# Tile 0's cell chain in halves of 256 tokens, two norms shared by two engines

## The chip, the cores and the metric

The program runs on one core of one Trainium2 chip. A core has TensorE (matmuls, PE in the profile; its weight loads are PEld), VectorE (DVE), ScalarE (ACT), GpSimd (POOL) and SyncE (SP, which only issues transfers here). The engines run their own instruction streams and meet at semaphores. The metric is the device time of one execution in microseconds; lower is better.

## The reference

The input is x of shape 2 x 2048 x 128: 4096 tokens of 128 numbers. Four blocks follow one another, each as x = layernorm(x + block(x)), without learned scale:

```python
x = _layernorm(x + linear_attention(x))          # 16 heads, chunks of 128 tokens
x = _layernorm(x + int8_linear(x))               # x quantised by ONE scale over all tokens
x = _layernorm(x + lstm(x))                      # below
x = _layernorm(x + moe(x))                       # 8 experts, the 2 best, and a shared one
```

The third block is the one that the change touches:

```python
f, i, o, z = split(x @ W.T + b);  f, i, o = sigmoid(...);  z = tanh(z)
c = f * c + i * z                 # along the 2048 tokens of each sequence
h = o * tanh(layer_norm(c) * ln_w + ln_b)
```

The scale of the quantisation needs the largest value of the whole output of the attention. So no tile can go on to the second block before all 4096 tokens have been through the first.

## The kernel before

The tokens are cut into eight tiles of 512 (NT = 8, TILE = 512), each of four groups of 128 (SUB = 4, P = 128). The first phase runs the attention over all tiles. Then, from about 185 us on, a passage that the code calls `ramp` (L244) takes tile 0 through the blocks two and three, with tile 1 behind it, and reaches tile 0's mixture of experts. After that `moe_tile` runs eight times: TensorE does the matmuls of tile t, and between its blocks stand the steps of `recur` (blocks two and three up to the cell) for tile t + 2 and of `emit` (from the cell's norm to the routing weights) for tile t + 1.

Every engine has its own `ramp`, `recur`, `emit` and `quantise`. The steps are numbered, and `ramp` writes out by hand in which order an engine meets them; an engine that has nothing to do in a step passes it by. Engines execute strictly in that order, so a wait in one step holds up all later steps of its engine. For tile 0 the chain is:

- Steps 15, 17, 19, 21 of `recur`: TensorE makes the four gates f, i, z, o (`product3`, three matmuls each: high and low parts of the operands), each in a PSUM bank of its own for tile 0 (pb[4], pb[0], pb[1], pb[2]; `gate_bank`).
- Steps 16, 18, 20, 22: ACT takes the tanh of each (L620, L625, L629, L635). POOL makes f_gate from tanh_f (L966).
- Step 20: DVE makes iz from tanh_i and tanh_z (L1310). Step 21: DVE's scan gives the cell (L1318), and the last column goes to `carry` (L1327).
- Step 24: TensorE turns the cell, four transposes of 128 x 128 into the bank ps_cell (pb[6]); every transpose goes through the helper at L1558. DVE takes the statistics (L1261), aggregates them (L1265) and adds the epsilon (L1270).
- POOL raises to the power -0.5 (L942), DVE makes the shift (L1275), and for tile 0 DVE alone norms the four groups into c_norm (`norm`, L1279). For other tiles ACT does the norms (`layer_norm`, L587).
- `emit` 3: TensorE turns c_norm into ps_b (pb[7]). `emit` 4: ACT takes its tanh with the learned scale (L655). `emit` 7: DVE makes h2 (L1352) and y_lstm (L1356).
- `emit` 9, 10: TensorE turns y_lstm, DVE takes statistics; POOL, DVE: power and shift; `emit` 13: DVE alone norms four groups into x3 (L1279). `emit` 15 to 17: TensorE turns x3, ACT rounds it (x3T_hi, L667), DVE takes the rest (x3T_lo, L1370). The first hidden block of the experts (`up(0, 0, 0)`) needs both.

For tile 1 the same passage holds, in between: the norm of x2 (ACT, L587), the quantised tile 2 (`quantise`: DVE xs L1339, ACT xqT L642), x2T_hi, x2T and x2T_lo (ACT L611, L616; DVE L1304), and tile 1's gates.

Where TensorE has nothing to do in the ramp, `keep_busy` (L1757) issues matmuls whose result nobody reads, as many as the table FILL says for the step; a key (t, step) is a step of `recur` for tile t, ("out", step) one of `emit` for tile 0. They go into a bank that is free. In the profile they are L1760, with w_hi and wT_hi as operands.

Order of the ramp around the change (`first`: recur of tile 0, `second`: recur of tile 1, `rounded`: quantise, `out`: emit of tile 0):

```python
first(20, 21, 22, 24)
rounded(2, 7); second(9, 10); rounded(2, 8); first(25); rounded(2, 9)
out(0); second(12, 13); out(3, 4); second(15, 16)
out(7, 9); second(17, 18); out(10, 11, 13, 14); second(19)
out(15, 16, 17); up_first(); second(20, 21, 22); out(18.5, 19)
```

## Time and profile before

| | |
|---|---|
| time, median of 3 runs | 542.87 us (542.49 to 543.17) |
| the profiled execution | 542.71 us, its span 541.0 us |
| TensorE busy | 492.3 us (91% of the span) |
| DVE busy | 400.4 us (74%) |
| ACT busy | 323.8 us (60%) |
| POOL busy | 304.4 us (56%) |
| mean granted clock of TensorE | 0.977 of full speed |

The profile is of one execution. Times in it are microseconds from the start of the span; durations are those of single instructions or of groups in a row. The span is what lies between the first and the last instruction; the execution's own time is 1.7 us longer. TensorE's matmuls overlap: those of 512 columns take 0.39 us each and follow one another at 0.23 us, at full clock. In a row, "x4" means four instructions merged, and "[0.56 <-PE bank L1558]" means that the engine was idle for 0.56 us and that the instruction named ended the wait. "bank" is a PSUM bank (buffer numbers are left out), "bank0to" one of the banks 0 to 3; "cell", "iz", "h" and "x" stand for cell2, iz2, h2 and x2 or x3.

### The profile page before, as it was taken

What the parts mean: (1) busy time and instruction counts of PE and PEld (TensorE: products, weight loads), DVE (VectorE), ACT (ScalarE), POOL (GpSimd) and SP (SyncE); (2) the same over time, 40 slices, a digit from 0 to 9 for tenths busy, and PEclk for the clock granted to TensorE, in tenths of its full rate; (3) what the DMA queues carried; (4) which work ended last, traced back from release to release, by engine and by line L of the source; (5) the groups of instructions that cost most, each with busy time, mean ns of one, the idle gap of its engine ahead of it and who ended that gap; (6) DMA issues with size and microseconds to landing.
All of it is one profiled execution on the core that took longest, in us unless ns stands there. A gap on an engine that the chain in (4) does not pass through costs nothing. (4 is left out here: it accounts for less than half of the span.)

```text
span 541.0 us, 12686 instructions
## 1 busy us (share of the span) xinstructions
PE 492.3 (91%) x4293; PEld 396.5 (73%) x4293; DVE 400.4 (74%) x1110; ACT 323.8 (60%) x712; POOL 304.4 (56%) x411
## 2 busy tenths in 40 slices
PE   4899999999999697879999999999999999999994
PEld 3788888888887565666777777777777777777783
DVE  3376587686696776867877977977977886878685
ACT  4564765765763334357667667658658657666653
POOL 8444464463463214166576576676676676557563
PEclk9699999999999889989999999999999999999998
DMA  5610000000000000000000000000000000000001
GB/s 146 152 34 1 22 22 3 22 22 3 2 4 2 1 1 2 1 1 0 2 0 3 19 1 1 21 1 2 19 2 1 21 0 2 21 1 1 21 0 40
DMA packets 15078, 8.37 MB, mean 15 GB/s; under 512 B 1603, under 2 KB 15014, under 8 KB 15014
## 3 DMA queue, kind: packets, MB, share of 16 engines
q1 hardware_dynamic: 15014, 7.56, 5.3%
q8 instruction: 34, 0.56, 0.4%
q14 instruction: 30, 0.25, 0.2%
HBM read 5.46 MB, written 2.10 MB: 14 GB/s over the span
## 5 line engine op out<-in xcount | busy, mean ns | idle before, releaser
L993 POOL TENSOR_TENSOR hid_lo<-hid,hid_hi 128x512 fp32r<-128x512 f32 (+1 forms) x111 | 143.6, 1295 | 99.0 <-ACT hid_hi L699 94.9
L1440 DVE TENSOR_TENSOR gu<-bank0to,w_bc 128x512 f32<-128x512 f32 x88 | 60.7, 689 | 32.9 <-PE bank0to L1566 31.2
L1562 PE MATMUL bank0to<-x3T_hi,w_hi 128*128 128x512 f32 (+1 forms) x192 | 79.0, 411 | 0.0
L1566 PE MATMUL bank0to<-x3T_lo,w_hi 128*128 128x512 f32 (+1 forms) x192 | 76.3, 398 | 0.0
L1563 PE MATMUL bank0to<-x3T_hi,w_lo 128*128 128x512 f32 (+1 forms) x192 | 76.2, 397 | 0.0
L699 ACT ACTIVATE hid_hi<-hid 128x512 fp32r<-128x512 f32 (+1 forms) x112 | 69.9, 624 | 7.4 <-DVE hid L1448 6.1
L1102 DVE TENSOR_TENSOR scores<-bank0to,causal_half 128x768 f32<-128x768 f32 x32 | 30.6, 957 | 45.9 <-PE bank0to L1633 45.7
L1444 DVE TENSOR_TENSOR hid<-gu,bank0to 128x512 f32<-128x512 f32 x64 | 44.0, 688 | 20.4 <-ACT bank0to L688 18.7
L688 ACT ACTIVATE bank0to<-bank0to 128x512 f32<-128x512 f32 x64 | 37.6, 587 | 30.1 <-PE bank0to L1566 30.0
L1562 PE MATMUL bank<-hid_hi,w_hi 128*128 128x512 f32 (+1 forms) x112 | 45.0, 402 | 0.0
L1566 PE MATMUL bank<-hid_lo,w_hi 128*128 128x512 f32 (+1 forms) x112 | 44.4, 397 | 0.1
L1563 PE MATMUL bank<-hid_hi,w_lo 128*128 128x512 f32 (+1 forms) x112 | 44.5, 397 | 0.0
L1566 PEld LDWEIGHTS bank0to<-x3T_lo,w_hi 128*128 128x128 f32 (+1 forms) x192 | 36.1, 188 | 9.2 <-DVE x3T_lo L1370 0.3
L515 ACT ACTIVATE v_own<-v_tok 32x128 f32<-32x128 f32 x128 | 40.5, 316 | 3.0
L1563 PEld LDWEIGHTS bank0to<-x3T_hi,w_lo 128*128 128x128 f32 (+1 forms) x192 | 36.2, 189 | 7.4
L1562 PEld LDWEIGHTS bank0to<-x3T_hi,w_hi 128*128 128x128 f32 (+1 forms) x192 | 36.1, 188 | 7.3
L1633 PE MATMUL bank0to<-qT,k_heads 32*128 32x64 f32 (+1 forms) x1024 | 36.2, 277 | 0.0
L1633 PEld LDWEIGHTS bank0to<-qT,k_heads 32*128 32x128 f32 x1024 | 32.6, 190 | 4.4 <-issue 1.3
L952 POOL TENSOR_TENSOR rstd<-var_eps,minus_half 128x4 f32<-128x4 f32 x27 | 30.4, 1127 | 4.0
L1675 PE MATMUL bank<-scores,v_own 128*36 128x64 f32 (+1 forms) x1024 | 30.0, 213 | 0.0
L1675 PEld LDWEIGHTS bank<-scores,v_own 128*36 128x36 f32 x1024 | 26.4, 117 | 4.7 <-issue 0.3
L863 POOL TENSOR_SCALAR a_var<-a_mv 128x4 f32<-128x4 f32 x7 | 1.4, 195 | 46.7 <-DVE a_mv L1156 46.7
(240 smaller groups left out, 1187.0 us busy)
## 6 DMA issues: line engine op xcount, KB each, us to landing
x_cur<-in_L_attn_x_dram SPq DMA_DIRECT2D x8, 256.0 KB, 2.8
out_dram<-x SPq DMA_DIRECT2D x7, 256.0 KB, 2.3
w_ff<-in_L_ffn_W_dram SPq DMA_DIRECT2D x2, 704.0 KB, 5.8
w_ff<-in_L_ffn_W_dram SPq DMA_DIRECT2D x8, 88.0 KB, 5.2
w_ff<-in_L_ffn_Ws_dram SPq DMA_DIRECT2D x2, 176.0 KB, 6.1
w_nat<-in_L_attn_W_dram SPq DMA_DIRECT2D x1, 256.0 KB, 3.5
out_dram<-x SPq DMA_DIRECT2D x2, 128.0 KB, 1.8
w_raw<-in_L_ffn_weight_int_dram SPq DMA_DIRECT2D x1, 128.0 KB, 4.3
```

Source lines behind the costliest of these rows:

```text
L515: nc.scalar.activation(v_own[p][32 * r:32 * r + 32, :, QUADS * b:QUADS * (b + 1), r, 0:D], v_tok[p][32 * b:32 * b + 32, :, r::4, 0:D], ACT ...
L688: nc.scalar.activation(ps_g[j % 3][:], ps_g[j % 3][:], ACT.Silu).then_inc(s["silu_ready"], 1)
L699: nc.scalar.activation(hid_hi[b][0:m], hid[b][0:m], ACT.Copy).then_inc(s["hi_ready"], 1)
L993: nc.gpsimd.tensor_tensor(hid_lo[b][0:m], hid[b][0:m], hid_hi[b][0:m].bitcast(F32), ALU.subtract)\
L1102: nc.vector.tensor_tensor(scores[:], ps_scores, causal_half[:].unsqueeze(1).to_broadcast([P, QUADS, SCORES]), ALU.mult).then_inc(s["masked ...
L1440: nc.vector.tensor_tensor(gu[j % 2][:], ps_u[j % 2][:], w_bc[p][:], ALU.mult)\
L1444: nc.vector.tensor_tensor(hid[b][:], gu[j % 2][:], ps_g[j % 3][:], ALU.mult)\
L1562: nc.tensor.matmul(o, w1, x_hi, start=first, stop=False)
L1563: nc.tensor.matmul(o, w0, x_hi, start=False, stop=False)
L1566: return nc.tensor.matmul(o, w1, x_lo, start=False, stop=last)
L1633: ins = nc.tensor.matmul(ps_scores[:, g, at:at + span], k_heads[p][rows, 4 * n + b, :, :].rearrange("p r j -> p (r j)"), qT[p][rows, end - ...
L1675: ins = nc.tensor.matmul(ps_numT[rows, end - size:end], v_own[p][:, n, QUADS * b + g, :, :].rearrange("p r d -> p (r d)"), scores[:, g, at ...
```

## The change

For tile 0 alone, everything from tanh_z to y_lstm's statistics is done for tokens 0 to 255 first and then for tokens 256 to 511: tanh_z, iz, the scan (whose second half starts from the last column of the first), the turns of the cell, their statistics, the turns of c_norm, tanh_c, h2, y_lstm, its turns and their statistics. On DVE the halves alternate: iz, scan, iz, scan; and h2, y_lstm, h2, y_lstm. The turns of the second half go into another bank than those of the first (`half_bank`): the cell's into pb[4], c_norm's and y_lstm's into pb[1]. The statistics of a half wait only for the turns of that half. Both norms, c_norm and x3, are shared: DVE does the groups 0 and 1, ACT the groups 2 and 3 (`half_norm`, which was there for x2 of tile 0; it waits for the shift and does two groups). The turns of c_norm still wait for all four groups. The semaphores for the first halves are those of the attention phase, counted past their last value. Four entries of FILL are smaller: (0, 21) 7 to 4, (1, 12) 8 to 4, (1, 15) 4 to 2, ("out", 15) 5 to 4.

```diff
@@ -227,14 +227,18 @@
...
+        def half_bank(half, ps, other):
+            return (ps, other)[half]
         def gate_bank(t, step):
...
-        FILL = {("amax", 7): 3, ("x1 0", 7): 4, ("x1 1", 7): 17, (1, 2): 3, (0, 21): 7, (1, 12): 8, (1, 15): 4, (1, 17): 3, (1, 19): 3,
-                ("out", 15): 5}
+        FILL = {("amax", 7): 3, ("x1 0", 7): 4, ("x1 1", 7): 17, (1, 2): 3, (0, 21): 4, (1, 12): 4, (1, 15): 2, (1, 17): 3, (1, 19): 3,
+                ("out", 15): 4}
...
         def x1T_bank(t):
...
@@ -321,6 +325,16 @@
...
+        taken_over = {"tz_half": ("expq_ready", NT), "tc_half": ("expk_ready", NT), "iz_half": ("expq_min", NT),
+                      "cell_half": ("expk_min", NT), "h2_half": ("q_ready", NT), "yl_half": ("k_ready", NT),
+                      "cellT_half": ("q_ps", NT), "cnT_half": ("num_turned", NC), "ylT_half": ("score_ps", NC)}
+        s.update({name: s[former] for name, (former, _) in taken_over.items()})
+        past = {name: count for name, (_, count) in taken_over.items()}
+        def half_done(eng, name):
+            eng.wait_ge(s[name], past[name] + 1)
...
@@ -626,6 +640,12 @@
...
                 elif step == 20:
...
+                    if t == 0:
+                        for half, done in enumerate(("tz_half", "tz_ready")):
+                            tok = slice(2 * P * half, 2 * P * (half + 1))
+                            nc.scalar.activation(tanh_z[:, tok], gate_bank(0, 19)[:, tok], ACT.Tanh, bias=gate_b[:, 3:4])\
+                              .then_inc(s[done], 1)
+                        return
...
                 elif step == 22:
@@ -645,17 +665,30 @@
...
                 if step == 0:
...
+                        half_norm(1, lambda n: c_norm[:, n, :], lambda n: pb[4][:, P * n:P * n + P])
...
                 elif step == 4:
+                    if t == 0:
+                        for half, done in enumerate(("tc_half", "tc_ready")):
+                            if half:
+                                act.wait_ge(s["cnT_ps"], 1)
+                            else:
+                                half_done(act, "cnT_half")
+                            tok = slice(2 * P * half, 2 * P * (half + 1))
+                            nc.scalar.activation(tanh_c[:, tok], half_bank(half, ps_b, pb[1])[:, tok], ACT.Tanh,
+                                                 bias=ln_cols[:, 1:2], scale=ln_cols[:, 0:1]).then_inc(s[done], 1)
+                        return
...
                 elif step in (13, 14):
...
+                        if step == 13:
+                            half_norm(2, lambda n: x3[p][:, n, :], lambda n: pb[1][:, P * n:P * n + P])
...
@@ -1264,6 +1297,20 @@
...
+            def half_stats(k, ps, other, first, second):
+                for half in range(2):
+                    if half:
+                        dve.wait_ge(s[second], 1)
+                    else:
+                        half_done(dve, first)
+                    for n in (2 * half, 2 * half + 1):
+                        nc.vector.bn_stats(stats[k][:, n, :], half_bank(half, ps, other)[:, P * n:P * n + P])\
+                          .then_inc(st_r[k], 1)
+                for n in range(SUB):
+                    dve.wait_ge(st_r[k], n + 1)
+                    nc.vector.bn_aggr(mv[k][:, n, :], stats[k][:, n, :]).then_inc(mv_r[k], 1)
             def norm_var(k, t, eps):
...
@@ -1303,13 +1350,34 @@
...
+                elif step == 20 and t == 0:
+                    dve.wait_ge(s["ti_ready"], 1)
+                    for half in range(2):
+                        tok = slice(2 * P * half, 2 * P * (half + 1))
+                        if half:
+                            dve.wait_ge(s["tz_ready"], 1)
+                        else:
+                            half_done(dve, "tz_half")
+                        nc.vector.scalar_tensor_tensor(iz2[:, tok], tanh_i[:, tok], 1.0, tanh_z[:, tok], ALU.add, ALU.mult)\
+                          .then_inc(s[("iz_half", "iz_ready")[half]], 1)
+                        if half:
+                            dve.wait_ge(s["iz_ready"], 1)
+                            half_done(dve, "cell_half")
+                        else:
+                            half_done(dve, "iz_half")
+                            dve.wait_ge(s["f_ready"], 1)
+                        nc.vector.tensor_tensor_scan(cell2[0][:, tok], f_gate[:, tok], iz2[:, tok],
+                                                     cell2[0][:, 2 * P - 1:2 * P] if half else carry[:], ALU.mult, ALU.add)\
+                          .then_inc(s[("cell_half", "cell_ready")[half]], 1)
+                    dve.wait_ge(s["cell_ready"], 1)
+                    nc.vector.tensor_copy(carry[:], cell2[0][:, TILE - 1:TILE]).then_inc(s["carry_ready"], 1)
                 elif step == 20:
...
-                elif step == 21:
+                elif step == 21 and t > 0:
...
@@ -1326,8 +1394,11 @@
...
                 elif step == 24:
-                    dve.wait_ge(s["cellT_ps"], t + 1)
-                    layer_stats(1, t, lambda n: ps_cell[:, P * n:P * n + P])
+                    if t == 0:
+                        half_stats(1, ps_cell, pb[4], "cellT_half", "cellT_ps")
+                    else:
+                        dve.wait_ge(s["cellT_ps"], t + 1)
+                        layer_stats(1, t, lambda n: ps_cell[:, P * n:P * n + P])
...
@@ -1344,7 +1415,23 @@
...
             def emit(t, p, step):
                 if step == 0 and norm_at_once(1, t):
-                    norm(1, t, lambda n: c_norm[:, n, :], lambda n: ps_cell[:, P * n:P * n + P])
+                    norm(1, t, lambda n: c_norm[:, n, :], lambda n: ps_cell[:, P * n:P * n + P], subs=(0, 1))
+                elif step == 7 and t == 0:
+                    dve.wait_ge(s["to_ready"], 1)
+                    for half in range(2):
+                        tok = slice(2 * P * half, 2 * P * (half + 1))
+                        if half:
+                            dve.wait_ge(s["tc_ready"], 1)
+                        else:
+                            half_done(dve, "tc_half")
+                        nc.vector.scalar_tensor_tensor(h2[:, tok], tanh_o[0][:, tok], 1.0, tanh_c[:, tok], ALU.add, ALU.mult)\
+                          .then_inc(s[("h2_half", "h2_ready")[half]], 1)
+                        if half:
+                            dve.wait_ge(s["h2_ready"], 1)
+                        else:
+                            half_done(dve, "h2_half")
+                        nc.vector.scalar_tensor_tensor(y_lstm[:, tok], h2[:, tok], 0.5, x2T[0][:, tok], ALU.mult, ALU.add)\
+                          .then_inc(s[("yl_half", "ylstm_ready")[half]], 1)
                 elif step == 7:
...
@@ -1356,12 +1443,15 @@
...
                 elif step == 10:
-                    dve.wait_ge(s["yl_ps"], t + 1)
-                    layer_stats(2, t, lambda n: ps_b[:, P * n:P * n + P])
+                    if t == 0:
+                        half_stats(2, ps_b, pb[1], "ylT_half", "yl_ps")
+                    else:
+                        dve.wait_ge(s["yl_ps"], t + 1)
+                        layer_stats(2, t, lambda n: ps_b[:, P * n:P * n + P])
...
                 elif step == 13 and norm_at_once(2, t):
-                    norm(2, t, lambda n: x3[p][:, n, :], lambda n: ps_b[:, P * n:P * n + P])
+                    norm(2, t, lambda n: x3[p][:, n, :], lambda n: ps_b[:, P * n:P * n + P], subs=(0, 1))
                 elif step == 17:
...
@@ -1789,6 +1879,16 @@
...
+                elif step == 24 and t == 0:
+                    pe.wait_ge(s["tf_ready"], 1)
+                    for half, done in enumerate(("cellT_half", "cellT_ps")):
+                        if half:
+                            pe.wait_ge(s["cell_ready"], 1)
+                        else:
+                            half_done(pe, "cell_half")
+                        for n in (2 * half, 2 * half + 1):
+                            ins = turn(half_bank(half, ps_cell, pb[4])[:, P * n:P * n + P], cell2[0][:, P * n:P * n + P])
+                        ins.then_inc(s[done], 1)
                 elif step == 24:
...
@@ -1820,9 +1920,24 @@
...
+                    for half in (0, 1) if t == 0 else ():
+                        for n in (2 * half, 2 * half + 1):
+                            ins = turn(half_bank(half, ps_b, pb[1])[:, P * n:P * n + P], c_norm[:, n, :])
+                        ins.then_inc(s[("cnT_half", "cnT_ps")[half]], 1)
+                    if t == 0:
+                        return
...
+                elif step == 9 and t == 0:
+                    for half, done in enumerate(("ylT_half", "yl_ps")):
+                        if half:
+                            pe.wait_ge(s["ylstm_ready"], 1)
+                        else:
+                            half_done(pe, "yl_half")
+                        for n in (2 * half, 2 * half + 1):
+                            ins = turn(half_bank(half, ps_b, pb[1])[:, P * n:P * n + P], y_lstm[:, P * n:P * n + P])
+                        ins.then_inc(s[done], 1)
                 elif step == 9:
...
```

## Rows read from the trace of the kernel before

**Rows 1.** timeline, z gate to c_norm (start us, us, engine, line, operation; idle before)
```profile
202.34 0.69 ACT L629 ACTIVATE tanh_z<-bank0to,gate_b 128x512 f32<-128x512 f32 x1
...
203.12 0.69 DVE L1310 SCALAR_TENSOR_TENSOR iz<-tanh_i,tanh_z 128x512 f32<-128x512 f32 x1 [0.26 <-issue]
...
203.85 1.28 DVE L1318 TENSOR_TENSOR_SCAN cell<-f_gate,carry,iz 128x512 f32<-128x512 f32 x1
...
205.19 0.66 PE L1558 MATMUL bank<-ident,cell 128*128 128x128 f32 x4 [0.56 <-DVE cell L1318]
...
205.88 0.89 DVE L1261 BATCH_NORM_STATS2 stats<-bank 128x6 f32<-128x128 f32 x4 [0.56 <-PE bank L1558]
...
208.38 0.16 DVE L1275 SCALAR_TENSOR_TENSOR shift<-mv,rstd 128x4 f32<-128x4 f32 x1 [0.43 <-POOL rstd L942]
...
208.58 1.36 DVE L1279 TENSOR_SCALAR c_norm<-bank,rstd,shift 128x128 f32<-128x128 f32 x4
```

**Rows 2.** timeline, what stands beside it on ACT, TensorE and DVE
```profile
206.32 1.65 ACT L587 ACTIVATE x<-y_ffn,shift,rstd 128x128 f32<-128x128 f32 x4 [2.60 <-POOL shift L955]
...
207.99 0.72 ACT L642 ACTIVATE xqT<-xs,minus_magic 128x512 bf16<-128x512 f32 x1
...
208.43 2.12 PE L1760 MATMUL bank0to<-w_hi,wT_hi 128*128 128x512 f32 x8
...
209.21 0.59 ACT L616 ACTIVATE x2T<-bank 128x512 f32<-128x512 f32 x1
209.89 0.69 DVE L1304 TENSOR_TENSOR x2T_lo<-bank,x2T_hi 128x512 fp32r<-128x512 f32 x1
```

**Rows 3.** timeline, turns of c_norm to the first hidden block
```profile
210.39 0.60 PE L1558 MATMUL bank<-ident,c_norm 128*128 128x128 f32 x4
...
211.02 0.78 ACT L655 ACTIVATE tanh_c<-bank,ln_cols 128x512 f32<-128x512 f32 x1 [1.22 <-PE bank L1558]
...
211.84 0.69 DVE L1352 SCALAR_TENSOR_TENSOR h<-tanh_o,tanh_c 128x512 f32<-128x512 f32 x1 [1.25 <-ACT tanh_c L655]
212.56 0.69 DVE L1356 SCALAR_TENSOR_TENSOR y_lstm<-h,x2T 128x512 f32<-128x512 f32 x1
...
214.00 0.89 DVE L1261 BATCH_NORM_STATS2 stats<-bank 128x6 f32<-128x128 f32 x4 [0.75 <-PE bank L1558]
...
216.71 1.36 DVE L1279 TENSOR_SCALAR x<-bank,rstd,shift 128x128 f32<-128x128 f32 x4
...
218.13 0.66 PE L1558 MATMUL bank<-ident,x 128*128 128x128 f32 x4 [0.95 <-DVE x L1279]
...
220.27 0.50 PE L1566 MATMUL bank0to<-x3T_lo,w_hi 128*128 128x512 f32 x1
```

**Rows 4.** instructions of lines 715 and 1484 (durations ns min/median/max, starts, forms)
```profile
L715 ACT ACTIVATE yT<-bank x2: 378/382/385, 533.5 to 533.8; 128x256 f32<-128x256 f32 x2
...
L1484 DVE TENSOR_TENSOR y_moe<-bank,x x2: 424/424/424, 534.4 to 535.7; 128x256 f32<-128x256 f32 x2
```

**Rows 5.** timeline, POOL in tile 1's norms of x2 and of the cell
```profile
203.32 0.55 POOL L949 TENSOR_SCALAR minus<-mv 128x4 f32<-128x4 f32 x1
204.02 1.93 POOL L952 TENSOR_TENSOR rstd<-var_eps,minus_half 128x4 f32<-128x4 f32 x1
...
229.80 1.02 POOL L952 TENSOR_TENSOR rstd<-var_eps,minus_half 128x4 f32<-128x4 f32 x1
```

**Rows 6.** busy time and clock of three stretches; timeline at 232.9
```profile
core 0: us, PE busy (x) PEld busy (x) DVE busy (x) ACT busy (x) POOL busy (x), PEclk, DMA share, GB/s
202.00:219.00 17.00, 12.87 (x65) 9.50 (x64) 11.45 (x43) 7.42 (x14) 6.49 (x8) 1.00 0.01 1
185.36:192.18 6.82, 5.77 (x15) 3.53 (x15) 4.82 (x18) 1.76 (x3) 0.65 (x2) 0.50 0.00 0
233.14:236.56 3.42, 3.42 (x11) 2.71 (x9) 1.25 (x2) 1.75 (x4) 2.31 (x3) 0.50 0.02 5
...
232.90 0.39 PE L1769 MATMUL bank<-w8T,xqT 128*128 128x128 bf16 x4 [2.76 <-ACT c_norm L587]
```


## The prediction

> **What bounds the kernel now.** I read the page first. Over the whole span TensorE is busy 91% of the time, and from about 233 us on it is the engine that everything else follows, so the length of that part is fixed by its matmuls. The change touches only the passage before it, where tile 0 goes alone through its cell and its two norms. The timeline of 202 to 221 us shows what bounds that passage: one chain of dependent instructions from engine to engine, in which each engine idles until the one before has done all 512 tokens [rows 1, 3]. The reader is to see there how the start of each row is the end of the row above it: tanh_z, iz, the scan, four turns on TensorE, four statistics, and so on to the three matmul forms of the first hidden block. TensorE's matmuls in this passage that carry data are few; the rest are fillers with no user (w_hi against wT_hi), and they end no wait except where noted below. So a microsecond taken out of the chain moves every later instruction forward by one: no DMA and no other input gates the passage, and the chain of tile 1 (iz, scan, cell, c_norm) starts behind x3T of tile 0 on ACT and DVE, so it moves too. I take the pass-through as 1, with one reservation about the clock (rivals).
>
> **The change, part by part.** Half durations are not in the passage itself; the nearest rows give them. A 512-column ACT copy takes 0.59 us and a 256-column one 0.38 [rows 2, 4], so halving saves 0.21: half a Tanh is 0.69 - 0.21 = 0.48, half of tanh_c 0.78 - 0.21 = 0.57. DVE's two-operand instruction falls from 0.69 to 0.42 [rows 1, 4]: a fixed part near 0.15 and the rest by length; that makes half the scan 0.15 + 1.13/2 = 0.72. Bounds for what no row shows: half a scan lies between 0.64 (exactly half of 1.28) and 1.28, half a Tanh between 0.35 and 0.69. I take the values nearest the 256-column rows. Dependent DVE instructions follow one another at 0.04.
>
> *First stretch, z to the cell's statistics.* tanh_z ends at 202.82 and 203.30 instead of 203.03. DVE is free from 202.86 (0.26 us of idling before iz), so iz of half 0 goes 202.90 to 203.32, scan 0 to 204.08, iz 1 to 204.54, scan 1 to 205.30. That is 0.17 later than now (205.13): two extra instructions of about 0.15 each and their gaps, less the earlier start. It is paid back behind it. Now the statistics start 0.75 after the scan, since all four turns (0.66) lie between [rows 1]. Afterwards the first half is turned while scan 1 runs, into another bank, and DVE reads it at once behind the carry copy: from 205.50. The second half needs two turns, 0.53 behind the scan, 205.83; the third statistic starts at 205.90 and the fourth ends at 206.38 instead of 206.77. Gain 0.39. The variance, POOL's power and the shift follow as before (an unbroken chain), so the shift is done at 208.15 instead of 208.54.
>
> *First norm, shared.* DVE does two of four (0.75), done at 208.95. The other two go into ACT's queue behind tile 1's x2 norm (to 207.97) and xqT (to 208.71) [rows 2]; at 1.65/4 each they end at 208.71 + 0.83 = 209.54. Now DVE ends at 209.94, but TensorE turns c_norm only at 210.39, because eight fillers started at 208.43 stand in front [rows 2, 3]. With four the fillers are through near 209.5, so the turns begin at 209.60. What the share costs: x2T_hi and x2T of tile 1, queued behind the two norms on ACT, end at 209.54 + 1.09 = 210.63 instead of 209.80. That is now the last thing before tanh_c, whose first half could otherwise start at 210.05: ACT gives back about 0.6 us. It also pushes DVE's x2T_lo (0.69, waits for x2T) to 210.67 to 211.36, in front of h2 in DVE's queue, and with it tile 1's f gate by 0.8 us. Nothing of tile 1's gates ends a wait in this passage: its tanh_z stands behind x3T_hi in ACT's queue.
>
> *Second stretch.* tanh_c of half 0 ends at 211.20, of half 1 at 211.69. DVE is free at 211.36 and then runs h, y, h, y in halves: four times 0.42 with gaps, 211.40 to 213.20, against 213.25 now. So almost nothing is gained at y_lstm. Behind it the same as at the cell: the turns of half 0 lie beside DVE (TensorE has tile 1's f gate, from 211.4, and two fillers ahead of them, to about 212.8, still early enough), the last two turns cost 0.53 instead of 0.75, the third statistic starts at 213.73 and the fourth ends at 214.21 instead of 214.89. Gain 0.68 in all. Power and shift follow; the norm of x3 can start at 216.03 instead of 216.71.
>
> *Second norm, shared.* ACT is idle there (tanh_i of tile 1 ends near 215.2), so its two run beside DVE's two: 0.05 to wake up and 0.83, against 1.36 on DVE alone [rows 3]. The turns of x3 start at 216.93 instead of 218.13. Gain 1.20. In front of them TensorE has tile 1's z gate and three fillers, whose last one issues near 216.6: no delay.
>
> *Fillers.* Ten fewer in all, 0.23 us each. Those in front of x3T's users are not waited for: the first hidden block's low-part matmul started at 220.27, when x3T_lo was done [rows 3]. I count them at nothing, their only cost being what they keep up, the clock.
>
> The sum: profiled execution 542.71 us around a span of 541.0, less 1.20, is 541.5. That execution lies 0.16 below the median of the runs shown (542.87), so the gain against the median would be 1.2 to 1.4.
>
> **A rule against it.** POOL's power of tile 1's first norm takes 1.93 us while DVE scans, and 1.02 without such company; it starts at 204.02 and ends 0.82 after the scan [rows 1, 5]. The Trainium skill, "SBUF — State Buffer", section "Who interferes with whom", says that a VectorE instruction with two SBUF inputs and a GpSimd instruction that reads SBUF exclude each other, and that the one issued first keeps the port for its whole length. The durations here agree with it. What it would do is the second rival.
>
> **The rivals.**
>
> *The low clock after the 2.8 us gap goes away.* TensorE waits 2.76 us for tile 1's c_norm, until 232.90, and just behind it its clock falls to 0.50 for 3.42 us [rows 6]; matmuls then start 0.43 apart instead of 0.23, so that stretch costs about 1.7 us. The gap is not shortened but it moves forward by 1.2 us, and whether a fall follows a gap may depend on where the gap lies in time. For: the shorter gaps from 202 to 219 are followed by no fall [rows 6], so one is not a matter of course. Against: this is the longest gap of the passage, and the runs shown lie within 0.7 us of one another. Time: 541.5 - 1.7 = 539.8.
>
> *POOL gets in between DVE's pieces.* With four instructions instead of two, POOL's power may start in the gap behind iz 1 (204.54) and hold scan 1 for its 1.02. The scan then ends at 206.3, the first chain is 1.0 later, xqT waits for xs (209.3), the two norms on ACT end at 210.1 and x2T at 211.2. That is 0.6 over my forecast: 542.1. For: POOL's minus ended at 203.87, just as DVE changed from iz to the scan [rows 1, 5]. Against: the power could as well wait through, as now, or read its 4 columns and let go; then tile 1's norm on ACT would start earlier, and up to 0.5 more would be gained (541.0).
>
> *Shorter halves don't pay.* If half a Tanh and half a scan cost nearly what whole ones do (upper bounds), scan 1 ends 1.3 later and y_lstm 0.8 later; what is left is the faster turns and the shared x3 norm: 542.4.
>
> *Slower: the fillers were needed.* Ten fillers are gone and the engine idles longer around 209.5, 210.3 to 211.4 and 213. If the clock falls in this passage and stays at its lower level for as long as it did from 185.36 to 192.18, 6.82 us [rows 6], while TensorE is the bound from 218 on, half of that is lost: 3.4 - 1.2 = 2.2 slower, 544.9. It decides against the change once more than 2.4 us of TensorE-bound time are spent at the low level. For: the fall at 233 came behind a gap, and this passage gets emptier. Against: the clock stayed full through it so far [rows 6], and none of its gaps grows beyond the longest that it has.
>
> **How the numbers follow.** Forecast 0.50 (own range 540.9 to 542.0), no low clock later 0.17 (539.8), POOL in between or short halves unpaid 0.23 (542.0 to 542.4), slower 0.10 (543.1 to 544.9, by how much low clock falls on bound time). 0.2% of the time, about what a measurement can tell from no change, is 1.09 us, a bound of 541.8 against the median. My forecast stands just beyond it: 0.37 of its 0.50 go to faster; with 0.17 and 0.01 of the third case that is 0.55. Same: 0.13 + 0.21 = 0.34. Slower: 0.11. The range 539.8 to 543.0 reaches from the clock's rival to past the third case and leaves out most of the slower one.
>
> **What would show it.** Right: the third cell statistic within 0.1 us of the second; c_norm's turns near 209.6; tanh_c waiting for ACT's x2T and not for TensorE; h2 behind x2T_lo; y_lstm's end near 213.2, unchanged; x3T's turns near 216.9; the hidden blocks shifted by 1.2. Wrong: scan 1 ending after 205.6, POOL's power shorter than 1.93, x3T's turns waiting behind fillers, or a granted clock under 1 between 200 and 229. The forecast as a whole is wrong if x3T comes 1.2 us earlier and the end does not.

## The result and the profile after

The changed kernel takes 539.21 us (median of five runs, 538.42 to 540.40) against 542.87 (542.49 to 543.17): 3.66 us less, ratio 0.9931, 95% interval 0.992 to 0.9942. The forecast was 541.5 and the range began at 539.8. The direction was right; the size was 2.7 times the forecast gain (1.37 against that median), and the range missed it.

The page of the changed kernel: span, TensorE's busy time, and the granted clock in 40 slices.

```profile
span 537.4 us, 12660 instructions
...
PE 489.7 (91%) x4283; PEld 393.2 (73%) x4283; DVE 402.4 (75%) x1110; ACT 325.3 (61%) x718; POOL 303.0 (56%) x411
...
PEclk9999999999999889999999999999999999999998
```

TensorE is busy 2.6 us less: 1.5 us less in the passage from tanh_z to x3's turns (11.66 before, 10.13 now), which has fewer fillers, 1.5 less between the gap's end and tile 0's y_moe (45.97 and 44.43), where the low clock had stretched the matmuls, against 0.4 more in the attention phase. The 8 that stood in the 18th slice of the clock (near 233 us) before is a 9 now: that is one half of the surprise, below. (The second slice was a 6 before. That is low clock from 14 to 25 us, which comes and goes from one execution to the next; see the last section.)

The timeline from the z gate to c_norm, the answer to [rows 1] and [rows 2] (start us, us, engine, line, operation; idle before and who ended it):

```profile
202.47 0.84 ACT L646 ACTIVATE tanh_z<-bank0to,gate_b 128x256 f32<-128x256 f32 x2
...
203.51 0.75 DVE L1369 TENSOR_TENSOR_SCAN cell<-f_gate,carry,iz 128x256 f32<-128x256 f32 x1
...
204.18 0.40 DVE L1361 SCALAR_TENSOR_TENSOR iz<-tanh_i,tanh_z 128x256 f32<-128x256 f32 x1
...
204.40 1.05 POOL L985 TENSOR_TENSOR rstd<-var_eps,minus_half 128x4 f32<-128x4 f32 x1
...
204.61 0.75 DVE L1369 TENSOR_TENSOR_SCAN cell<-f_gate,cell,iz 128x256 f32<-128x256 f32 x1
...
205.47 0.92 DVE L1308 BATCH_NORM_STATS2 stats<-bank 128x6 f32<-128x128 f32 x4
...
205.83 1.65 ACT L601 ACTIVATE x<-y_ffn,shift,rstd 128x128 f32<-128x128 f32 x4 [1.94 <-POOL shift L988]
...
208.20 0.73 DVE L1326 TENSOR_SCALAR c_norm<-bank,rstd,shift 128x128 f32<-128x128 f32 x2
208.23 0.79 ACT L608 ACTIVATE c_norm<-bank,shift,rstd 128x128 f32<-128x128 f32 x2
```

This execution runs 0.13 us behind the one of before at tanh_z (202.47 against 202.34), from the attention phase. That phase varies more than this: in the sixteen profiles of this study tanh_z starts between 200.66 and 203.01 us. So I count everything from tanh_z's start. The scan ends 2.89 us behind it (before: 2.79), the statistics begin at 3.00 (3.54), as the first half is turned while the second is scanned. What I had not put in the sum is the row of POOL's rstd: its power takes 1.05 us instead of 1.93 [rows 5], so tile 1's x2 norm on ACT begins 3.36 behind tanh_z and not 3.98, and ACT is free for its two groups of c_norm when the shift comes: both engines start at the same time.

The timeline on to the turns of x3, the answer to [rows 3]:

```profile
209.07 0.44 PE L1648 MATMUL bank<-ident,c_norm 128*128 128x128 f32 x2
...
209.39 0.60 ACT L630 ACTIVATE x2T<-bank 128x512 f32<-128x512 f32 x1
209.87 0.58 ACT L681 ACTIVATE tanh_c<-bank,ln_cols 128x256 f32<-128x256 f32 x1
210.08 0.69 DVE L1351 TENSOR_TENSOR x2T_lo<-bank,x2T_hi 128x512 fp32r<-128x512 f32 x1 [1.15 <-ACT x2T_hi L625]
...
210.69 0.42 DVE L1427 SCALAR_TENSOR_TENSOR h<-tanh_o,tanh_c 128x256 f32<-128x256 f32 x1
...
211.93 0.42 DVE L1433 SCALAR_TENSOR_TENSOR y_lstm<-h,x2T 128x256 f32<-128x256 f32 x1
...
212.92 0.48 DVE L1308 BATCH_NORM_STATS2 stats<-bank0to 128x6 f32<-128x128 f32 x2
...
215.21 0.81 ACT L608 ACTIVATE x<-bank0to,shift,rstd 128x128 f32<-128x128 f32 x2 [0.89 <-DVE shift L1322]
...
216.06 0.66 PE L1648 MATMUL bank<-ident,x 128*128 128x128 f32 x4
```

The turns of x3 start 13.59 us behind tanh_z's start; before it was 218.13 - 202.34 = 15.79. So the chain is 2.20 us shorter, not 1.20. One stretch of granted clock and busy time (TensorE's clock is the number before the DMA share) and the row of TensorE's longest gap, the answers to [rows 6]:

```profile
core 0: us, PE busy (x) PEld busy (x) DVE busy (x) ACT busy (x) POOL busy (x), PEclk, DMA share, GB/s
...
193.00:532.00 339.00, 315.58 (x1492) 242.85 (x1492) 267.01 (x704) 217.86 (x433) 210.16 (x242) 1.00 0.02 6
```

```profile
230.74 0.38 PE L1859 MATMUL bank<-w8T,xqT 128*128 128x128 bf16 x4 [2.64 <-ACT c_norm L601]
```

The gap is nearly as long as before (2.64 against 2.76), but no low clock follows it: from 193 to 532 us it is full. Before, the stretch from 233.14 to 236.56 had a granted clock of 0.50, the lower of TensorE's two levels (1.2 against 2.4 GHz). (All profiles also have low clock that begins between 182.9 and 185.9, and lasts 6.8 us in all but one [rows 6]. The start of that is called the first fall below, the one near 233 the second or late one; their instants are worked out from the slices of 1 us in which the clock is between 1.00 and 0.50.) Both halves can be read off against fixed marks. From the end of the gap to tile 0's first y_moe it is 47.32 us before (232.90 to 280.22) and 45.87 after (230.74 to 276.61): 1.45 us. From there to tile 7's first y_moe both take the same, 254.22 and 254.21. The spans differ by 3.6: 2.20 from the chain, 0.09 between x3's turns and the gap's end, 1.45 from the clock, less 0.13 of the later start.

### The profile page after: what moved, and what is told of

Read it like the earlier page. It is cut to its first block and busy times, and to the rows that moved or that the text cites. A ratio compares the mean times of both kernels' runs of the same rounds, so it can differ in the third digit from the quotient of the medians.

```text
span 537.4 us, 12660 instructions
## 1 busy us (share of the span) xinstructions
PE 489.7 (91%) x4283; PEld 393.2 (73%) x4283; DVE 402.4 (75%) x1110; ACT 325.3 (61%) x718; POOL 303.0 (56%) x411
## 5 line engine op out<-in xcount | busy, mean ns | idle before, releaser
L888 POOL TENSOR_SCALAR k_heads<-kT,in_quad 128x512 f32<-128x512 f32 x30 | 20.6, 702 | 12.8 <-DVE kT L1114 12.8
```

## The experiments

Each timed kernel ran beside kernel before on the same chip. I give two numbers for each: the time, and from the profile the chain, which is the distance from tanh_z's start to the start of x3's turns (15.79 before, 13.59 changed). The chain is free of what the attention phase and the clock at 233 do.

**Is the missing low clock worth 1.45 us?** Ten fillers in the gap itself, in both kernels.

```diff
                 if step == 2:
...
+                    if isinstance(t, int) and t == 2:
+                        pe.wait_ge(s["wT_ready"], 1)
+                        for _ in range(10):
+                            nc.tensor.matmul(ps_b[:], wT_hi[:, 0, :], w_hi[:, 0:TILE], start=True, stop=True)
                     if not (isinstance(t, int) and t < 2):
                         pe.wait_ge(nm_r[1], SUB * t)
```

> The kernel before with ten fillers (wT_hi against w_hi, 0.23 us each, into the bank of w_bc, which has been read by then) in front of the wait for tile 1's c_norm at 230.2 to 232.9. The chain is untouched. Theory A (1.5 us of the 3.66 gained are the clock, which no longer falls behind that gap; 2.1 are the chain): no granted clock under 1 at 233, the time falls by 1.3 to 1.8 us, to about 541.3. Rival B (the fall costs nothing, because what follows waits for other engines anyway, and all 3.66 come from the chain): the time stays at 542.9 though the clock stays full.

Measured: 541.75 us (540.95 to 542.37) beside 542.95; ratio 0.9971, interval 0.996 to 0.9982. Timeline of the gap, and then clock and busy time from 193 us on, of the kernel before with the fillers:

```profile
230.65 2.50 PE L1769 MATMUL bank<-w_hi,wT_hi 128*128 128x512 f32 x10
...
233.47 0.40 PE L1773 MATMUL bank<-w8T,xqT 128*128 128x128 bf16 x4 [0.32 <-ACT c_norm L587]
```

```profile
193.00:536.00 343.00, 319.43 (x1512) 246.75 (x1512) 269.48 (x711) 216.21 (x427) 212.03 (x243) 1.00 0.02 6
```

The fillers end 0.32 us before c_norm is there, so they hold nothing up, and the clock stays full. From the gap's end to the first y_moe it is 233.47 to 279.35, 45.88 us: the 1.45 of the changed kernel again, with its chain untouched. Theory A holds; B, that the fall costs nothing, is out. The median fell by 1.20, a little less than the 1.45 of the marks and than the 1.3 to 1.8 expected.

> The changed kernel with the same ten fillers in the same gap (228.1 to 230.7 there). Theory A: in the profiled execution no clock fell behind that gap, so these fillers bring nothing where it does not fall, and remove the slow ones among its executions, if the spread of 538.4 to 540.4 comes from there: the median 538.4 to 539.2, the spread under 1 us. Rival: the spread has another origin and stays at 2 us. If the fillers themselves cost (TensorE still busy with them when c_norm is done) it is 0.1 to 0.3 slower.

Measured: 539.18 us (538.31 to 539.87), the chain 13.61. Nothing gained at the median, as expected where no fall comes. The spread is 1.56, not under 1, so the low clock is not all of it. With the gap filled in both kernels the difference between them is 541.75 - 539.18 = 2.57 us, not far from the 2.20 of the chain; without the fillers it is 3.66. The 1.1 between the two differences is about what the filled gap was worth in the kernel before (1.20).

**The filler table alone, both ways.** The kernel before with the four smaller entries, the changed kernel with the old ones.

```diff
-        FILL = {("amax", 7): 3, ("x1 0", 7): 4, ("x1 1", 7): 17, (1, 2): 3, (0, 21): 7, (1, 12): 8, (1, 15): 4, (1, 17): 3, (1, 19): 3,
-                ("out", 15): 5}
+        FILL = {("amax", 7): 3, ("x1 0", 7): 4, ("x1 1", 7): 17, (1, 2): 3, (0, 21): 4, (1, 12): 4, (1, 15): 2, (1, 17): 3, (1, 19): 3,
+                ("out", 15): 4}
```

> The kernel before with the four smaller entries of the filler table alone (ten fillers fewer). Theory A: only the turns of c_norm gain, from 210.39 to about 210.0, as fillers stood in front of them; 0.3 to 0.4 us at x3T, time 542.5 if the clock behaves as before. Rival C (fewer fillers are a good part of the gain, by removing waits or by shifting the clock): 541 or less. Rival D (they are needed): the clock falls between 200 and 229 and the time is above 543.

Measured: 541.44 us (540.81 to 542.86) beside 542.95, ratio 0.997 (0.9959 to 0.9982). Timeline of the turns of c_norm:

```profile
208.35 1.17 PE L1760 MATMUL bank0to<-w_hi,wT_hi 128*128 128x512 f32 x4
...
209.92 0.66 PE L1558 MATMUL bank<-ident,c_norm 128*128 128x128 f32 x4 [0.40 <-DVE c_norm L1279]
```

The turns start when DVE is done and not behind fillers: 7.66 us behind tanh_z's start instead of 8.05. The chain is 15.45, 0.34 shorter, as theory A had it. But the time fell by 1.5. The eight runs stand in two groups, six at 540.8 to 541.8 and two at 542.5 and 542.9, and the profiled one (542.54) is of the second group and has the low clock from 232.6 on. The mean granted clock of the two long ones is 0.977 and 0.978, that of the six others 0.980 to 0.989. So rival C had a share: the second fall of the clock seems to have dropped out of most executions. No profile shows one of these, and why 0.34 us less of chain should do it stays open: the place of the gap, which is looked at below, changes little by that.

> The changed kernel with the old filler table (ten more fillers). Theory A: the turns of c_norm wait for eight fillers again (from 207.94, so to about 209.9 instead of 209.07), tanh_c starts 0.4 to 0.9 later, and the four of the other entries stand in front of the y_lstm turns: x3T 0.5 to 1.0 later, time 539.7 to 540.2. Rival: fillers are hidden on both sides, 539.2.

Measured: 540.48 us (539.46 to 541.29), chain 14.06. Timeline of the fillers, the turns of c_norm and tanh_c:

```profile
207.56 2.12 PE L1850 MATMUL bank0to<-w_hi,wT_hi 128*128 128x512 f32 x8
...
209.52 0.38 PE L1648 MATMUL bank<-ident,c_norm 128*128 128x128 f32 x2
...
209.94 0.56 ACT L681 ACTIVATE tanh_c<-bank,ln_cols 128x256 f32<-128x256 f32 x1 [0.32 <-PE bank L1648]
```

Eight fillers end in front of the turns and cost 0.47 us of chain, a little under the 0.5 to 1.0 expected; tanh_c now waits for TensorE. The time is above the 539.7 to 540.2 expected. Again two groups, 539.5 to 540.0 and 541.0 to 541.3, and the profile, of the second, has the fall.

**The halves, one stretch at a time.** First tanh_z, iz, the scan and the cell's turns whole again, the rest as changed.

```diff
-                elif step == 20 and t == 0:
...
-                elif step == 21 and t > 0:
+                elif step == 21:
...
-                        ins = turn(ps_cell[:, P * n:P * n + P], cell2[p][:, P * n:P * n + P])
+                        ins = turn((pb[4] if t == 0 and n > 1 else ps_cell)[:, P * n:P * n + P], cell2[p][:, P * n:P * n + P])
```

> The changed kernel with tanh_z, iz, the scan and the cell's turns whole again (groups 2 and 3 still turned into the second bank, norms still shared). Measure: from tanh_z's start to the turns of x3, 15.79 us before and 13.59 after. Theory P (POOL's power of tile 1's x2 norm is no longer held up by a whole scan; it went from 1.93 to 1.05 us, and that moved tile 1's x2 norm and all of ACT's queue forward): the power takes 1.9 again, the x2 norm starts 0.5 later relative to tanh_z, ACT's c_norm half stands behind xqT again, and 0.8 to 1.1 are lost, 14.4 to 14.7. Rival (only the direct 0.39 of earlier statistics counts): 14.0.

Measured: 540.64 us (539.84 to 541.09), chain 14.10. Timeline of POOL's power, tile 1's x2 norm, c_norm's half on DVE, and x3's turns:

```profile
203.88 1.92 POOL L979 TENSOR_TENSOR rstd<-var_eps,minus_half 128x4 f32<-128x4 f32 x1
...
206.19 1.65 ACT L601 ACTIVATE x<-y_ffn,shift,rstd 128x128 f32<-128x128 f32 x4 [2.59 <-POOL shift L982]
...
208.45 0.73 DVE L1320 TENSOR_SCALAR c_norm<-bank,rstd,shift 128x128 f32<-128x128 f32 x2
...
216.31 0.66 PE L1618 MATMUL bank<-ident,x 128*128 128x128 f32 x4
```

The power takes 1.92 again and the x2 norm starts 3.98 behind tanh_z. But the loss is 0.51, between the rival's 0.41 and the theory's 0.8. The reason is in the third row: c_norm can't start before 6.24 behind tanh_z on DVE either (5.73 in the changed kernel), and ACT starts its two groups at 6.27. The earlier statistics and the earlier x2 norm are worth 0.5 together. That neither is worth anything alone follows from the two start times, as the turns of c_norm wait for all four groups; no run of the changed kernel has only one of them.

Then c_norm's turns, tanh_c, h2, y_lstm and its turns whole.

```diff
-                elif step == 7 and t == 0:
...
-                    if t == 0:
-                        half_stats(2, ps_b, pb[1], "ylT_half", "yl_ps")
...
+                    dve.wait_ge(s["yl_ps"], t + 1)
+                    layer_stats(2, t, lambda n: (pb[1] if t == 0 and n > 1 else ps_b)[:, P * n:P * n + P])
```

> The changed kernel with c_norm's turns, tanh_c, h2, y_lstm and its statistics whole again (y_lstm's groups 2 and 3 still in the second bank). From tanh_z's start to the turns of x3 13.59 after. Theory: four turns behind y_lstm instead of two and no statistics beside them, less the fixed parts of two DVE instructions: 0.4 to 0.5 lost, 14.05. Rival (the halves let h2 start earlier, too, since tanh_c ends earlier): 0.8 to 1.0 lost, 14.5.

Measured: 540.08 us (539.40 to 541.00), chain 13.96. Timeline:

```profile
210.62 0.69 DVE L1417 SCALAR_TENSOR_TENSOR y_lstm<-h,x2T 128x512 f32<-128x512 f32 x1
...
212.06 0.49 DVE L1284 BATCH_NORM_STATS2 stats<-bank 128x6 f32<-128x128 f32 x2 [0.75 <-PE bank0to L1619]
...
212.47 0.48 DVE L1284 BATCH_NORM_STATS2 stats<-bank0to 128x6 f32<-128x128 f32 x2
...
215.62 0.66 PE L1619 MATMUL bank<-ident,x 128*128 128x128 f32 x4 [0.32 <-ACT x L608]
```

y_lstm ends 9.65 us behind tanh_z's start and in halves 9.88: the halves make y_lstm itself later. The statistics then start 0.75 behind it instead of 0.16. The net is 0.37, near the 0.45 expected; the rival with 0.8 is out.

**The shared norms.** x3 by DVE alone:

```diff
-                        if step == 13:
-                            half_norm(2, lambda n: x3[p][:, n, :], lambda n: pb[1][:, P * n:P * n + P])
...
-                    norm(2, t, lambda n: x3[p][:, n, :], lambda n: ps_b[:, P * n:P * n + P], subs=(0, 1))
+                    norm(2, t, lambda n: x3[p][:, n, :], lambda n: half_bank(n // 2, ps_b, pb[1])[:, P * n:P * n + P])
```

> The changed kernel with x3's four groups normed by DVE alone. Theory: ACT stood idle, so the share is worth what it took off DVE: 1.36 against 0.81, 0.5 to 0.6 lost, 14.15 from tanh_z to the turns of x3. Rival: TensorE's turns wait for fillers there and half of it is hidden, 13.9.

Measured: 541.05 us (540.53 to 541.29), chain 14.16. Timeline:

```profile
214.46 0.72 DVE L1324 TENSOR_SCALAR x<-bank0to,rstd,shift 128x128 f32<-128x128 f32 x2
...
215.24 0.66 PE L1646 MATMUL bank<-ident,x 128*128 128x128 f32 x4 [0.52 <-DVE x L1324]
```

0.57 lost, as in the sum of the prediction. The time is 1.8 above the changed kernel. The profiled execution, the shortest of the five, has the late fall of the clock, at 230.9, and the mean clock of the other four (0.976 to 0.979) is no higher than its own (0.980). So most of the 1.8 is the clock's, and the norm is read from the chain.

c_norm by DVE alone, the same edit for the cell (pb[4] for groups 2 and 3):

> The changed kernel with c_norm's four groups normed by DVE alone. The prediction held that the share costs ACT 0.6 us in front of tanh_c. Theory Q (it costs what it gains): without it c_norm is done at about 209.56 instead of 209.02, tanh_c's first half can start near 210.05 instead of 209.87, but DVE's x2T_lo starts 0.5 earlier, so h2 starts at 210.6 against 210.69: from tanh_z to the turns of x3 13.5 to 13.7, no change. Rival R (the share is what helped): 0.5 lost, 14.1. Rival S (as predicted, the share holds tanh_c up): 0.3 or more gained, 13.3.

Measured: 540.33 us (540.09 to 540.50), chain 13.67. Timeline of c_norm, x2T_lo, the turns, tanh_c and h2:

```profile
208.44 1.36 DVE L1325 TENSOR_SCALAR c_norm<-bank,rstd,shift 128x128 f32<-128x128 f32 x4
...
209.72 0.68 DVE L1350 TENSOR_TENSOR x2T_lo<-bank,x2T_hi 128x512 fp32r<-128x512 f32 x1
...
209.86 0.44 PE L1647 MATMUL bank<-ident,c_norm 128*128 128x128 f32 x2 [0.51 <-DVE c_norm L1325]
...
210.34 0.56 ACT L680 ACTIVATE tanh_c<-bank,ln_cols 128x256 f32<-128x256 f32 x1 [0.79 <-PE bank L1647]
...
211.00 0.42 DVE L1426 SCALAR_TENSOR_TENSOR h<-tanh_o,tanh_c 128x256 f32<-128x256 f32 x1 [0.60 <-ACT tanh_c L680]
```

Theory Q: 0.08 of chain, nothing within what the profile can tell. Here tanh_c waits for TensorE and h2 for tanh_c; with the share tanh_c waits for x2T and h2 for x2T_lo. Two different waits at the same place. The profiled execution has no second fall, and its span is still 1.1 over the changed kernel's: 0.24 from the later start, 0.08 from the chain, 0.39 between tile 0's and tile 7's y_moe and 0.34 behind that. The last two are not traced to a cause. They are not of this edit alone: behind tile 7's first y_moe the last four profiles (the two with whole stretches and the two with a norm by DVE alone) have 6.88 to 7.28 us, and the other twelve 6.52 to 6.60. So the times of these four kernels hold 0.3 to 0.7 us that the chain does not explain.

**POOL's power.** The kernel before with the scan alone in halves.

```diff
-                    nc.vector.tensor_tensor_scan(cell2[p][:], f_gate[:], iz2[:], carry[:], ALU.mult, ALU.add)\
-                      .then_inc(s["cell_ready"], 1)
+                    if t == 0:
+                        nc.vector.tensor_tensor_scan(cell2[p][:, 0:2 * P], f_gate[:, 0:2 * P], iz2[:, 0:2 * P], carry[:],
+                                                     ALU.mult, ALU.add).then_inc(s["expk_min"], 1)
+                        dve.wait_ge(s["expk_min"], NT + 1)
+                        nc.vector.tensor_tensor_scan(cell2[p][:, 2 * P:], f_gate[:, 2 * P:], iz2[:, 2 * P:],
+                                                     cell2[p][:, 2 * P - 1:2 * P], ALU.mult, ALU.add)\
+                          .then_inc(s["cell_ready"], 1)
...
```

> The kernel before with tile 0's scan alone in two halves (iz whole). POOL's power of tile 1's x2 norm took 1.93 us beside the whole scan and 1.05 beside the halved iz and scan. Theory P (the power waits for the port until the running DVE instruction ends, and does not keep the next one waiting): it starts at 204.0 and ends about 0.3 after the first half scan, 204.9 to 205.2, 0.8 to 1.0 us long or up to 1.3; both half scans 0.75 long; tile 1's x2 norm starts 0.6 earlier; the scan's end is 0.2 later, so x3T's turns come 0.1 to 0.2 later, time 543. Rival L (whoever starts first keeps the port for its whole length): the second half scan takes 1.3 or starts 0.7 late, time 543.7. Rival O (the power's own length varies for another reason): it takes 1.9 again.

Measured: 542.06 us (539.98 to 543.37) beside 542.64, interval of the ratio 0.9972 to 1.0002: not told from no change. The chain is 15.71. Timeline of the two half scans and the power:

```profile
202.59 0.75 DVE L1319 TENSOR_TENSOR_SCAN cell<-f_gate,carry,iz 128x256 f32<-128x256 f32 x1
202.76 1.39 POOL L952 TENSOR_TENSOR rstd<-var_eps,minus_half 128x4 f32<-128x4 f32 x1
203.37 0.75 DVE L1322 TENSOR_TENSOR_SCAN cell<-f_gate,cell,iz 128x256 f32<-128x256 f32 x1
```

The power starts in the first half scan and ends at 204.15, 0.81 behind that half's end (203.34); beside the whole scan it ended 0.82 behind the whole scan's end [rows 1, 5]. In the changed kernel it ends 0.87 behind the iz of the second half (204.58), in which it starts. The second half scan takes its 0.75 while the power runs. A row shows a duration and not a wait, but what fits all of them is that POOL waits until the running DVE instruction ends, then goes on, and does not hold the next DVE instruction up: theory P; L and O are out. Its sizes were off: the power ends 0.81 behind the half scan and not 0.3, and tile 1's x2 norm starts 0.53 earlier (3.45 behind tanh_z).

**Can more be had?** The copy x2T of tile 1 behind tanh_c on ACT, DVE's x2T_lo no longer waiting for it, and two entries of the filler table down.

```diff
+                    if t == 1:
+                        return
                     nc.scalar.activation(x2T[p][:], ps_a[:], ACT.Copy).then_inc(s["x2T_ready"], 1)
...
+                        act.wait_ge(s["x2lo_ready"], 2)
+                        nc.scalar.activation(x2T[1][:], ps_a2[:], ACT.Copy).then_inc(s["x2T_ready"], 1)
...
-                    if t:
+                    if t > 1:
                         dve.wait_ge(s["x2T_ready"], t + 1)
...
-        FILL = {("amax", 7): 3, ("x1 0", 7): 4, ("x1 1", 7): 17, (1, 2): 3, (0, 21): 4, (1, 12): 4, (1, 15): 2, (1, 17): 3, (1, 19): 3,
+        FILL = {("amax", 7): 3, ("x1 0", 7): 4, ("x1 1", 7): 17, (1, 2): 3, (0, 21): 4, (1, 12): 4, (1, 15): 0, (1, 17): 3, (1, 19): 1,
```

> The changed kernel with tile 1's x2T copy moved on ACT behind tanh_c's halves (DVE's x2T_lo then waits for x2T_hi alone) and two entries of the filler table smaller ((1, 15) 2 to 0, (1, 19) 3 to 1). In the changed kernel h2 starts at 210.69 behind x2T_lo, which waits for that copy, and tanh_c starts behind the copy too. Theory: tanh_c's first half starts 0.35 earlier, x2T_lo 0.5 earlier, h2 0.4 earlier; x3T's turns 0.35 to 0.45 earlier (13.2 us behind tanh_z's start, against 13.59); tile 1's f gate 0.3 later at no cost. Time 538.6 to 539.0 where the clock does not fall. Rival: tile 1's gates, later now, stand in front of y_lstm's or x3's turns on TensorE and take it all: 13.6.

Measured: 538.60 us (538.45 to 540.74) beside 539.25 for the changed kernel; chain 13.48. Timeline of h2, x2T, tile 1's f gate, y_lstm's turns and their statistics:

```profile
209.60 0.42 DVE L1431 SCALAR_TENSOR_TENSOR h<-tanh_o,tanh_c 128x256 f32<-128x256 f32 x1
209.85 0.59 ACT L686 ACTIVATE x2T<-bank 128x512 f32<-128x512 f32 x1
...
210.59 0.47 PE L1656 MATMUL bank<-x2T_hi,wT_hi 128*128 128x512 f32 x1 [1.48 <-ACT x2T L686]
...
211.36 0.38 PE L1652 MATMUL bank<-ident,y_lstm 128*128 128x128 f32 x2
...
211.78 0.50 DVE L1312 BATCH_NORM_STATS2 stats<-bank 128x6 f32<-128x128 f32 x2 [0.49 <-PE bank L1652]
```

h2 starts 7.75 behind tanh_z's start instead of 8.22, so the step does what it should. But tile 1's f gate now waits for x2T until 210.59, and y_lstm's turns stand behind it in TensorE's order: of the 0.45 by which y_lstm ends earlier only 0.11 are left. The rival was mostly right. Against kernel before the ratios are 0.9931 (0.9912 to 0.9949) and 0.9938 (0.9919 to 0.9957) for the changed one; they can't be told apart.

> The last one with ten fillers in the gap behind the first hidden blocks. Theory: the same chain, the second fall of the clock gone from all executions: 538.5 to 538.9, the spread under 1.5 us (what is left of it are the first phase and the tail). Rival: the fillers cost 0.1 to 0.3 where no fall would come: no better than the last one.

Measured: 538.74 us (538.63 to 539.28). Its median is the same within 0.14, and its spread is 0.65 instead of 2.3: with the gap filled, none of five executions is above 539.3. One execution of 540.74 made most of that 2.3, and the changed kernel with the gap filled still had a spread of 1.56, so five executions do not show that the fillers alone make a kernel steady.

**What decides the fall.** First the changed kernel again:

> The changed kernel itself, beside the other kernels of this call. Over eight profiles so far the granted clock's second fall, where it comes, comes 47.78 us after its first (at about 185), and it comes where TensorE's gap behind tile 0's first hidden blocks ends 46.4 us or more after that first fall, and not where it ends 46.05 or less after it. Theory: median 539.0 to 539.6, most executions without the second fall, one in some five with it, 1.4 us longer. Rival (the separation is chance): a profile that breaks it.

Measured: 539.25 us (538.43 to 540.82), chain 13.60, no second fall in the profile, the gap's end 45.8 behind the first fall. Then a pure delay: fillers in front of x3's turns, five in the changed kernel, six in the kernel before.

```diff
                     pe.wait_ge(nm_r[2], SUB * (t + 1))
+                    for _ in range(5 if t == 0 else 0):
+                        nc.tensor.matmul(pb[3][:], wT_hi[:, 0, :], w_hi[:, 0:TILE], start=True, stop=True)
```

> The changed kernel with five fillers in front of x3's turns, so that everything from there on, TensorE's gap behind the first hidden blocks included, comes about 1.15 us later; nothing else is touched. Theory (the second fall of the clock is a matter of when the gap comes, counted from the first fall: seen with gaps that end 46.4 to 47.7 us after it, not with 45.4 to 46.05, nor with 48.6): the gap ends at 46.2 to 47.1 after the first fall, most executions fall, and the time is 539.2 + 1.15 + 1.45 = 541.6 to 541.9. Rival (a fall is a matter of the fillers before it or of chance): 540.4.

Measured: 541.17 us (540.71 to 541.75), 1.9 above the changed kernel, between the 541.6 to 541.9 expected and the rival's 540.4: three executions are at 540.7 to 540.9 and three at 541.4 to 541.8. x3's turns start 14.87 us behind tanh_z, 1.28 later. Clock (the number before the DMA share) of the slices in which it falls:

```profile
184.00:185.00 1.00, 0.33 (x2) 0.14 (x2) 0.86 (x6) 0.00 (x0) 0.36 (x1) 0.76 0.00 0
232.00:233.00 1.00, 1.00 (x4) 0.81 (x4) 0.69 (x1) 0.48 (x2) 0.68 (x2) 0.66 0.08 16
```

0.76 in the slice from 184 is a fall at 184.5 (0.24 lost of 0.50 is 0.48 of the slice), 0.66 one at 232.3; the gap had ended at 231.56, 47.1 behind the first. The low clock is back in the profile. The five fillers are the only edit; they end near 217.1, 15 us ahead of that fall. None of the six executions has a mean clock above 0.987, where seven of the eleven of the changed kernel have 0.989 or 0.990; a profile without the late fall and without low clock from 14 to 25 us has 0.989 to 0.991.

> The kernel before with six fillers in front of x3's turns, everything from there on about 1.4 us later. Theory: the gap then ends 48.9 after the first fall, too late for the second one; the 1.45 that the fall costs are gained back and the time is 542.6 to 543.0, as before, with a full clock at 233. Rival: the fall stays and the time is 544.2.

Measured: 542.79 us (542.20 to 545.25) beside 543.21, interval of the ratio 0.9988 to 1.0015: 1.4 us of added delay cost nothing. That is what the theory says if most executions lose the fall; the rival's 544.2 is out for the median. The profiled execution is not one of those: it took 544.16, and it has low clock in a place where no other profile shows it, from 206.38 to 209.78, inside the passage:

```profile
207.11 3.33 PE L1760 MATMUL bank0to<-w_hi,wT_hi 128*128 128x512 f32 x8
...
210.28 0.60 PE L1558 MATMUL bank<-ident,c_norm 128*128 128x128 f32 x4
```

The eight fillers take 3.33 us instead of 2.12, and c_norm's turns start 9.62 us behind tanh_z, 1.57 later than before. In that one the late fall came too, though the gap ended 48.3 us behind the first. So the delay seems to move the fall out of most executions, not of all. Four of the eleven executions have a mean clock of 0.989, and none of the sixteen of the kernel before beside it is above 0.986. The same kind of filler thus brings the low clock back in one kernel and takes it away in the other, so it is not the fillers as such that do it.

Over the profiles without fillers in the gap, measured from the first fall (182.9 to 185.9) to the end of the gap: no fall near 233 at 45.5, 45.5, 45.8, 45.8, 45.9 and 46.1; a fall at 46.4, 46.8, 47.1, 47.5, 47.7 and 48.3; none at 48.6 (the half scans): the band has an upper end too. Where it comes it stands 47.8 us behind the first (184.80 to 232.58 with few fillers, 183.10 to 230.88 in x3 by DVE, 185.36 to 233.14 before). The chain moved the gap from 47.5 to 45.5. This rests on 13 profiles, one of each kernel (two of the changed one), and the distance from the first fall to tanh_z itself varies from 16.98 to 18.16 us in twelve of them. It does not say why the kernel before with fewer fillers mostly escapes the fall.

## Why the prediction was wrong, and where it was right

Two steps failed. The forecast kept the low clock behind the gap, which is gone: 1.45 us. And its chain was too long: x3's turns were to come 14.59 us behind tanh_z and came at 13.59. These two make up the miss of 2.3, less 0.13 of the later start and 0.1 between span and time. The measured chain was ahead of the sum by 0.66 at c_norm's turns, 0.84 at h2's start, 0.98 at y_lstm's end, 1.00 at x3's turns.

**Step: the low clock behind the gap was taken to stay.** The prediction had the other case as a rival, priced at 1.7 (measured 1.45), and gave it 0.17. The case inside the second rival in which POOL's power gets through earlier ("up to 0.5 more would be gained") got no chance of its own. They came together, and the range allowed for one. With the low clock kept, the measured chain would have given about 540.7, inside the range, and that would have been luck.

**Step: POOL's power was taken as unchanged.** This is the term of the sum that failed. The x2 norm of tile 1 was kept at 206.32. It moved 0.62 forward, and with it the share of c_norm on ACT (predicted to start 6.37 behind tanh_z, measured 5.76). By the time of c_norm's turns the sum was 0.66 too late. The row for it was there: POOL's minus had ended just as DVE changed instructions [rows 5]; I used it for a rival in which POOL keeps DVE waiting, and that is what the half scans refute. The rule cited there, from "SBUF — State Buffer", section "Who interferes with whom" of the Trainium skill, agrees as to who waits for whom, POOL for the DVE instruction with two inputs in SBUF. That the one that starts first has the port for its whole instruction is what the section "SBUF: two separate sides" of the same page of the Trainium skill says. That POOL, once it has the port, keeps it for the whole length of its own instruction is not what the two timelines show: the second half scan ran unstretched, 0.75 us, beside the power. The measurement decides.

**Step: x2T and x2T_lo in front of h2.** The mechanism was right, tanh_c behind x2T and h2 behind x2T_lo. Its price was a little high: ACT began x2T_hi 0.10 before its c_norm groups ended, so x2T ended 0.97 behind them and not 1.09, and h2 started 0.61 behind x2T_lo's start and not 0.73. That the share holds the passage up by about 0.6 us ("ACT gives back about 0.6 us") is wrong by experiment: without the share x2T_lo does start 0.60 earlier (7.01 behind tanh_z instead of 7.61), but tanh_c then waits for c_norm's turns, and the chain is 0.08 longer. In the sum ACT's two groups ended no sooner than DVE alone would have been done with four, because the x2 norm stood in front of them.

**Step: y_lstm "almost nothing gained".** The four half instructions on DVE take 1.66 us, not 1.80: they follow one another closer than 0.04 after each. With the earlier start, y_lstm ended 9.88 behind tanh_z instead of 10.91 before; predicted was 10.86. The rest of that step was right in size: the statistics start 0.16 behind y_lstm's end, the second pair of them 0.57 behind it (0.53 predicted), and the halves are worth 0.37 by experiment. But the turns of half 0 were not ahead of use: they ended at 212.47, 0.12 behind y_lstm's end.

**Step: the earlier cell statistics.** They were to end 0.39 earlier and ended 0.51 earlier (3.92 behind tanh_z's start, before 4.43). 0.07 of the difference is the scan: its end was predicted at 2.96 and came at 2.89, because the second iz starts 0.08 before the first half scan has ended.

**Step: the x3 norm shared.** Predicted 0.52 (1.20 less 0.68), measured 0.57 by taking it away. Right.

**Step: the fillers at nothing.** Right for those in front of x3's users: from x3's turns to the low-part matmul it is 2.14 before and 2.15 after. Those in front of c_norm were in the sum. What the sum left out is the clock: fewer fillers alone are 0.34 of chain and 1.5 of time.

**The other rivals.** That short halves don't pay is out: a half scan is 0.75 against 0.72 assumed. That the fillers were needed did not come true for the changed kernel, but its mechanism exists: one profile of the delayed kernel shows low clock inside the passage, at a price of 1.57 us with eight fillers in it.

## What to carry to other kernels

Before costing an instruction that is split, look at who waits for it on the other engine: here the piece of DVE work beside which POOL's power stood became shorter, and that freed ACT 0.62 us earlier, which was the next bound. A chain that gains 2 us in front of a long gap of TensorE can gain or lose 1.5 more, because whether the clock falls there depended, in most of these profiles, on when the gap came; measure such a change with a few fillers in the gap too, so that place and chain are told apart. And two engines that must both be ready (ACT's queue and DVE's shift, here) are one term of the sum: by the start times above, improving either alone would have brought nothing.

## What the runs showed of the hardware

The late fall of the granted clock is not tied to the gap's end: it came from 0.6 us before it (delayed kernel before: 233.68 against 234.24) to 1.4 us behind it, when TensorE was already at work again (old table: gap's end 230.82, fall at 232.18), and in all six profiles that have it 47.8 us behind the execution's first one. The low clock then lasts 3.4 us and costs about 1.45: from the gap's end to tile 0's first y_moe it is 45.87 to 45.91 us in the ten profiles without the late fall and 47.20 to 47.36 in the six with it. The low clock from 14 to 25 us, seen in some profiles and not in others, shows no cost that stands out: tanh_z starts at 202.05 to 202.71 in the six profiles that have it and at 201.66 to 203.01 in the seven that have none there. In the three others the clock is low from 15 to 22 us, and tanh_z starts at 200.66 to 201.08; why is open. A DVE scan of 256 columns takes 0.75 us, one of 512 takes 1.28, and POOL's power on 128 x 4, 1.02 us long by itself, ended 0.82, 0.81 and 0.87 us after the DVE instruction in which it started, which was 1.28, 0.75 and 0.40 us long.
